# Rotated self attention in transposed layout, with merged weights, its own normalisation, and four unread products at its start

## The edit

The separate normalisation stage ahead of the attention goes; the attention normalises its own rows and turns them four tiles at a time. Four 128-row weights (queries, queries with their halves swapped, keys, keys swapped) give four products of 512 columns with features on partitions, so that the rotation is two multiplications with a bias and an addition on VectorE. The weights of values and output are multiplied into one at the start, the value bias goes through the output weight into one bias. The softmax's division is applied to the weighed rows. The weighing is made of 32 x 32 pieces. Many buffers are doubled, and scores and weighing of a block are issued among the products of the next one. At the start TensorE also issues four products of 512 columns whose results are not read.

```diff
+        wqk, wvt, wo, bqk, bv, bo = (W[n] for n in ("wqk", "wvt", "wo", "bqk", "bv", "bo"))
...
+        parts = [[sb(f"part{m}{n}", [P, WB]) for n in range(2)] for m in range(2)]
+        roped = [[sb(f"roped{m}{n}", [P, WB]) for n in range(2)] for m in range(2)]
+        v = [sb(f"v{n}", [P, TB, D]) for n in range(2)]
...
+        xt_ps = ps("xt_ps", [P, WB])
+        qk_ps = [ps(f"qk_ps{m}", [P, WB]) for m in range(4)]
+        v_ps, sc_ps, o_ps = ps("v_ps", [P, TB, D]), ps("sc_ps", [P, 512]), ps("o_ps", [P, TB, P])
...
+            def merge_weights():
+                nc.tensor.matmul(o_ps[:, 0, :], wvt[:, :], wo[:, :], start=True, stop=True)
+                nc.tensor.matmul(o_ps[:, 1, :], bv[:, 0:1].broadcast_to([P, P]), wo[:, :], start=True,
+                                 stop=True).then_inc(s["merged"], 1)
+
+            def turn_rows(i):
+                pe.wait_ge(norms.xn_dve, stage * NBLK + i + 1)
+                pe.wait_ge(norms.xn_act, stage * NBLK + i + 1)
+                wait(pe, s["xnt_ready"], i)
+                for t in range(TB):
+                    last = nc.tensor.transpose(xt_ps[:, t * P:(t + 1) * P], XN[:, TB * i + t, :], con["ident"])
+                last.then_inc(norms.xt_ready, 1)
+
+            def project(i, m):
+
+                if m == 0:
+                    pe.wait_ge(s["xnt_ready"], i + 1)
+                wait(pe, s["turned"], 4 * (i - 1) + m + 1)
+                nc.tensor.matmul(qk_ps[m][:, :], wqk[:, m, :], XNT[:, group(i)], start=True,
+                                 stop=True).then_inc(s["qk_mm"], 1)
+
+            def values(i):
...
+                for t in range(TB * i, TB * i + TB):
+                    last = nc.tensor.matmul(v_ps[:, t % TB, :], XNT[:, t * P:(t + 1) * P], wvo[:, :], start=True,
+                                            stop=True)
...
             def weigh(i):
+                pe.wait_ge(s["p_turned"], i + 1)
                 pe.wait_ge(s["v_ready"], i + 1)
...
                 for t in range(TB):
+                    for r in quads:
+                        last = nc.tensor.matmul(o_ps[r, t, :], prT[i % 2][r, t, :], v[i % 2][r, t, :], start=True,
+                                                stop=True)
                 last.then_inc(s["o_mm"], 1)
...
+            merge_weights()
+            for n in range(4):
+                nc.tensor.matmul(qk_ps[n][:, :], wqk[:, n, :], XNT[:, group(n)], start=True, stop=True)
+            turn_rows(0)
             for i in range(NBLK):
+                project(i, 0)
+                project(i, 1)
+                if i:
+                    score(i - 1)
+                project(i, 2)
+                project(i, 3)
+                values(i)
                 if i + 1 < NBLK:
+                    turn_rows(i + 1)
+                if i:
+                    weigh(i - 1)
+            score(NBLK - 1)
+            weigh(NBLK - 1)
...
             place(0)
+            nc.scalar.activation(table[:, 1:2], con["positive"], ACT.Exp, scale=-1.0)
             for i in range(NBLK):
+                values(i)
+                if i + 1 < NBLK:
+                    place(i + 1)
+                if i:
+                    scaled(i - 1)
                 exponentials(i)
...
+            for i in range(NBLK - 1):
+                pool.wait_ge(s["xb_ready"], 1)
+                pool.wait_ge(s["o_scaled"], i + 1)
+                xb = X[:, i * TB:(i + 1) * TB, :]
+                nc.gpsimd.tensor_tensor(xb, o_rows[:, :, :], xb, ALU.add).then_inc(s["x_updated"], 1)
...
+            nc.vector.tensor_tensor(X[:, :, :], X[:, :, :], bias[:, :].unsqueeze(1).broadcast_to([P, T, D]),
+                                    ALU.add).then_inc(s["xb_ready"], 1)
+
+            def rope(i, m):
+
+                a = 2 * m
+                for n, angle in enumerate(("cos", "sin")):
+                    dve.wait_ge(s["qk_mm"], 4 * i + a + n + 1)
+                    wait(dve, s["k_roped" if m else "q_roped"], i)
+                    nc.vector.scalar_tensor_tensor(
+                        parts[m][n][:, :].rearrange("p (b q) -> p b q", q=S),
+                        qk_ps[a + n][:, :].rearrange("p (b q) -> p b q", q=S), bqk[:, a + n:a + n + 1],
+                        angles(angle, m), ALU.add, ALU.mult).then_inc(s["turned"], 1)
+                dve.wait_ge(s["turned"], 4 * i + a + 2)
+                wait(dve, s["scored"], i - 1)
+                nc.vector.tensor_tensor(roped[m][i % 2][:, :], parts[m][0][:, :], parts[m][1][:, :],
+                                        ALU.add).then_inc(s["k_roped" if m else "q_roped"], 1)
...
+            for i in range(NBLK):
+                rope(i, 0)
+                if i:
+                    maximum(i - 1)
+                rope(i, 1)
+                if i:
+                    probabilities(i - 1)
+                if i > 1:
+                    statistics(i - 2)
+            i = NBLK - 1
+            maximum(i)
+            statistics(i - 1)
+            probabilities(i)
+            dve.wait_ge(s["o_mm"], NBLK)
+            dve.wait_ge(s["rsum_ready"], NBLK)
+            for t in range(TB):
+                last = nc.vector.scalar_tensor_tensor(X[:, TB * i + t, :], o_ps[:, t, :], rsum[i % 2][:, t:t + 1],
+                                                      X[:, TB * i + t, :], ALU.mult, ALU.add)
+            last.then_inc(s["x_updated"], 1)
+            statistics(i)
...
-        layernorm_stage(nc, norms, "n4", X, XNT, con)
         rope_attention(nc, cx, norms, "a1", X, XNT, con, W["a1_"])
```

More of the change, by code:

```diff
@@ L1395, in rope_attention @@
     sem = lambda n: cx.enter_context(nc.semaphore(f"{name}_{n}"))
-    names = ("xb_ready", "xs_ready", "qkv_mm", "qk_ready", "v_ready", "cos_done", "swap_done", "roped",
-             "qkT_mm", "qkT_copied", "scored", "max_ready", "bias_ready", "exp_done", "rsum_ready", "probs_ready",
-             "pT_ready", "spread", "o_mm", "o_copied", "out_mm", "x_updated")
+    names = ("merged", "wvo_ready", "bias_ready", "xb_ready", "xnt_ready", "qk_mm", "turned", "q_roped", "k_roped",
+             "v_mm", "v_ready", "scored", "max_ready", "exp_done", "rsum_ready", "p_turned", "o_mm", "o_scaled",
+             "x_updated")
     s = {n: sem(n) for n in names}
@@ L1401, in rope_attention @@
     NBLK = T // TB
-    HALF = D // 2
+    WB = TB * P
+    stage = norms.stages
+    norms.stages += 1
     with ExitStack() as mem:
@@ L1405, in rope_attention @@
         ps = lambda n, sh: mem.enter_context(nc.psum_tensor(f"{name}_{n}", sh, F32))
[L1406 to L1420, removed]
+        wqk, wvt, wo, bqk, bv, bo = (W[n] for n in ("wqk", "wvt", "wo", "bqk", "bv", "bo"))
+        mv = sb("mv", [P, T, 2])
+        rvar, rstd, shift = sb("rvar", [P, T]), sb("rstd", [P, T]), sb("shift", [P, T])
+        table = sb("table", [P, 2])
+        XN = sb("rows", [P, T, D])
+        wvo, bias = sb("wvo", [P, D]), sb("bias", [P, D])
+        parts = [[sb(f"part{m}{n}", [P, WB]) for n in range(2)] for m in range(2)]
+        roped = [[sb(f"roped{m}{n}", [P, WB]) for n in range(2)] for m in range(2)]
+        v = [sb(f"v{n}", [P, TB, D]) for n in range(2)]
+        nmax, sums, rsum = ([sb(f"{k}{n}", [P, TB]) for n in range(2)] for k in ("nmax", "sums", "rsum"))
+        pr, prT = ([sb(f"{k}{n}", [P, TB, S]) for n in range(2)] for k in ("pr", "prT"))
+        o_rows = sb("o_rows", [P, TB, D])
+        xt_ps = ps("xt_ps", [P, WB])
+        qk_ps = [ps(f"qk_ps{m}", [P, WB]) for m in range(4)]
+        v_ps, sc_ps, o_ps = ps("v_ps", [P, TB, D]), ps("sc_ps", [P, 512]), ps("o_ps", [P, TB, P])
         block = mem.enter_context(nc.Block())
+        quads = [slice(S * b, S * b + S) for b in range(BT)]
+        group = lambda i: slice(i * WB, (i + 1) * WB)
+        angles = lambda n, m: con[n][:, m * S:(m + 1) * S].unsqueeze(1).broadcast_to([P, WB // S, S])
         @block.tensor
@@ L1427, in _ @@
             W["wait"](pe)
-            def project(i):
-                pe.wait_ge(s["xs_ready"], i + 1)
-                wait(pe, s["v_ready"], i)
[L1432 to L1444, removed]
+            def merge_weights():
+                nc.tensor.matmul(o_ps[:, 0, :], wvt[:, :], wo[:, :], start=True, stop=True)
+                nc.tensor.matmul(o_ps[:, 1, :], bv[:, 0:1].broadcast_to([P, P]), wo[:, :], start=True,
+                                 stop=True).then_inc(s["merged"], 1)
@@ L1446, in score @@
+            def values(i):
+                if i == 0:
+                    pe.wait_ge(s["wvo_ready"], 1)
+                wait(pe, s["v_ready"], i)
+                for t in range(TB * i, TB * i + TB):
+                    last = nc.tensor.matmul(v_ps[:, t % TB, :], XNT[:, t * P:(t + 1) * P], wvo[:, :], start=True,
+                                            stop=True)
+                last.then_inc(s["v_mm"], 1)
             def score(i):
-                pe.wait_ge(s["qkT_copied"], i + 1)
+                pe.wait_ge(s["q_roped"], i + 1)
+                pe.wait_ge(s["k_roped"], i + 1)
@@ L1448, in score @@
```

(159 more changed lines are left out.)

5 lines of the change are left out of this document (removed).

## What the kernel has to compute

```python
x = x + _L1_attn_ref(_layernorm(x), ...)

def _L1_attn_ref(x, w_qkv, b_qkv, w_o, b_o, ...):
    qkv = x @ w_qkv.T + b_qkv
    Q, K, V = jnp.split(qkv, 3, axis=-1)
    Q, K = (_rope(Q), _rope(K))   # [x1*cos - x2*sin, x1*sin + x2*cos]
    ...
    logits = jnp.einsum('bqd,bkd->bqk', Q, K) * scale + attn_bias
    attn = jax.nn.softmax(logits, axis=-1)
    attn_out = jnp.einsum('bqk,bkd->bqd', attn, V)
    return attn_out @ w_o.T + b_o
```

## Baseline

| what | us |
|---|---|
| median of 3 runs | 1136.65 |
| the profiled execution's own time | 1137.67 |
| its span | 1135.9 |
| busy in it: PE, PEld | 919.1, 791.6 |
| busy in it: DVE, ACT, POOL | 787.8, 638.2, 653.8 |
| mean granted TensorE clock, share of full speed | 0.910 |
| from 898.50 to 970.47 us: PE, DVE, ACT, POOL busy | 34.16, 38.71, 14.28, 18.30 |
| the same stretch: granted clock | 0.70 |

### One profiled run, no edit

How to read it: one execution, slowest core, us unless ns; L and a number is a source line. 1 busy time by engine, 2 the same in 40 slices (tenths; PEclk the granted TensorE clock), 3 DMA queues, 4 the chain that set the end, 5 groups by cost and what they waited for, 6 DMA issues and landing times. The chain is left out here.

```text
span 1135.9 us, 39968 instructions
## 1 busy us (share of the span) xinstructions
PE 919.1 (81%) x14428; PEld 791.6 (70%) x14429; DVE 787.8 (69%) x1782; ACT 638.2 (56%) x2010; POOL 653.8 (58%) x717
## 2 busy tenths in 40 slices
PE   2799999999689999796993899998999445549983
PEld 1678877788578889654992788787877334439872
DVE  6678788878677777653647688887888664566544
ACT  2788988888534444342422788888888321214330
POOL 4888888888222222134752888888887132027772
PEclk9899999999899999976996899999999776559996
DMA  7111111110400000010125110111110000101124
GB/s 225 35 26 39 37 31 25 37 37 2 168 2 1 0 0 0 1 38 14 49 77 220 44 37 24 37 37 30 26 37 3 2 1 1 37 17 49 51 47 134
DMA packets 24521, 47.67 MB, mean 42 GB/s; under 512 B 4800, under 2 KB 16576, under 8 KB 23808
## 3 DMA queue, kind: packets, MB, share of 16 engines
q1 hardware_dynamic: 20480, 38.56, 11.3%
q0 software_dynamic: 3968, 8.13, 2.6%
HBM read 39.47 MB, written 7.21 MB: 41 GB/s over the span
## 5 line engine op out<-in xcount | busy, mean ns | idle before, releaser
L428 ACT ACTIVATE x_probs<-x_sc,x_nmax 128x257 f32<-128x257 f32 x512 | 236.0, 474 | 66.8 <-DVE x_nmax L495 64.3
L572 PE MATMUL x_sc<-x_kt,x_qbd 128*128 128x257 f32 x1024 | 252.5, 390 | 4.3 <-ACT x_probs L428 2.8
L503 DVE STREAM_TRANSPOSE x_probsT<-x_probs 128x512 f32<-128x512 f32 x256 | 179.5, 701 | 82.5 <-ACT x_probs L428 79.3
L572 PEld LDWEIGHTS x_sc<-x_kt,x_qbd 128*128 128x128 f32 x1024 | 179.2, 191 | 39.0 <-ACT x_probs L428 13.4
L495 DVE TENSOR_REDUCE x_nmax<-x_sc 128x2 f32<-128x514 f32 x256 | 164.8, 673 | 22.9 <-PE x_sc L572 22.2
L307 POOL TENSOR_TENSOR x_qbd<-x_qt,consts 128x512 f32<-128x512 f32 x128 | 136.1, 1063 | 41.5 <-DVE x_qt L449 11.1
L408 ACT COPY cross_vb<-x_vs 32x512 f32<-32x512 f32 x192 | 117.4, 611 | 3.2
L591 PE MATMUL x_oacc<-x_probsT,cross_vb 128*32 128x32 f32 x8192 | 98.0, 199 | 11.2 <-DVE x_probsT L503 10.5
L428 ACT ACTIVATION_READ_ACCUMULATOR x_probs<-x_sc,x_nmax 128x1 f32 x512 | 103.9, 203 | 0.0
L1226 POOL DMA_INDIRECT f_rows<-inbox,source x62 | 63.8, 1030 | 69.4 <-POOLq L962 48.5
L558 PE MATMUL x_pj<-cross_ctx_hl,cross_whi 128*128 128x258 f32 x256 | 81.6, 340 | 25.9 <-POOL cross_ctx_hl L204 23.9
(11 more groups left out here) (227 smaller groups left out, 1847.8 us busy)
## 6 DMA issues: line engine op xcount, KB each, us to landing
cross_ctx_raw<-in_ctx SPq DMA_DIRECT2D x64, 258.0 KB, 3.8
w<-in_f_w SPq DMA_DIRECT2D x1, 3456.0 KB, 12.9
w<-in_f_w SPq DMA_DIRECT2D x1, 3072.0 KB, 10.6
inbox<-rows SPq DMA_DIRECT2D x2, 1024.0 KB, 4.5
rows<-f_outbox SPq DMA_DIRECT2D x8, 256.0 KB, 4.1
w<-in_f_w SPq DMA_DIRECT2D x1, 1728.0 KB, 18.6
w<-in_f_w SPq DMA_DIRECT2D x1, 1536.0 KB, 13.9
x<-in_x SPq DMA_DIRECT2D x2, 512.0 KB, 4.6
```

The source lines that it names most:

```text
L428: nc.scalar.activation(probs[q][:, j, :], sc[j // 2][:, j % 2, 0:KV], ACT.Exp, bias=nmax[q][:, j:j + 1], accum_out=sums[q][:, j:j + 1]).th ...
L503: nc.vector.transpose(probsT[q][:, 2 * h:2 * h + 2, :], probs[q][:, 2 * h:2 * h + 2, 0:256]).then_inc(s["p_transposed"], 1)
L572: last = nc.tensor.matmul(sc[j // 2][:, j % 2, 0:KV], qbd[p][:, b, G * j:G * (j + 1), :], KT[p][:, b, 0:KV], start=True, stop=True)
```

## Expected

The prediction took the old stage to be bound by a chain through the engines, none full. It summed 9 + 4 x 7 + 9 = 46 us in place of 80.3, 34 us less, giving 1103 us, range 1093 to 1114.

## Measured

Change in run time: -3.3%.

The changed kernel took 1100.16 us (median of 4 runs, 1099.56 to 1100.95), the kernel before 1137.43 us beside it (4 runs). The ratio is 0.9667, 95% interval 0.9639 to 0.9694: 37.3 us faster. In the profiled executions the spans are 1135.9 and 1097.8 us, 38.1 us apart.

The account below looks back on a forecast made before the run.

Parts of the forecast that it names:

- No engine full, one chain: Old stage, 80.3 us: a four-tile block takes about 16 us going round a chain through VectorE, TensorE and GpSimd.
- Two blocks at once: Attention stage after the change: two blocks in work at once, estimated at 7.5 to 8 us a block.
- 9 us in front: Stage start: statistics and rows as before, with bias addition (2.3 us) and unread products holding the first turn; about 9 us.
- 4 x 7 us of blocks: Middle of the stage: four blocks entered at 7 us each, because the first weighs nothing.
- 9 us behind: Stage end, behind the last block: 8 to 10 us, entered as 9.
- 7.5 to 8 us a block: Changed stage's blocks: estimated length of each, the chain from project to weigh included.
- TensorE was forecast busy for 7 to 9 us a block: TensorE per block at full clock: projections about 3.8 us, values 0.9, plus transposes, scores and weighing; 7 to 9 in all.
- VectorE was forecast busy for some 6 us: VectorE per block: four 512-column products at 0.69 us, two additions, about 1.7 us of maxima, transposes and statistics; some 6.
- The unread products: TensorE at stage start: four products begin at the low clock, end near 896.3 us and help hold the first turn.
- The other side: Whole stage: clock stays low, weighing products don't overlap, TensorE needs some 17 us a block; near 1143 us; slower: chance 0.02.

## Afterwards

### Why the prediction was right

The prediction said 1103 us, 1093 to 1114; it was 1100.16. Point by point:

**The cause.** The stage went from 80.3 to 42.4 us, and that is the whole gain. Its main part is that the chain each block runs through got shorter. With the changed kernel's blocks put one after another, so that the products, rotation, scores, softmax and weighing of a block are all issued ahead of the next block's products, it still took only 1109.67 us against 1137.43, its stage 50.2 us: 30.1 of the 37.9 us need no overlap of two such chains. From the other side, the kernel before with three links of its chain shortened took 1111.04 us, its stage 55.1 us: 25.2 of the 37.9. The three links are GpSimd's spreading of the weights (alone 6.8 us of the stage), GpSimd's cosine product that stalled VectorE (alone 7.9), and the low TensorE clock (alone 6.3); each of these prices is read from one trace and uncertain by some 2 us. That kernel leaves work out; the changed one still multiplies by the cosine, but on VectorE, beside TensorE's products. The remaining 4.9 us between those two kernels were not split: they hold the merged output weight, the missing turn of queries and keys, the own normalisation and another order on VectorE, less the cosine and a lower clock (0.84 against 0.93). Overlap of two blocks gave the last 7.9 us, a part of it by keeping the clock up.

**No engine full, one chain.** The prediction read the 16 us block as a chain through VectorE, GpSimd and TensorE and not as the load of one engine. This held: each single link that was taken out shortened the middle block by about its own price or somewhat more (without the spreading 2.2 us for an operation of 1.94, at the full clock 2.2 us for weighing, turn and output that are together 2.3 shorter, without the cosine product 2.8 us for sine products that are 2.2 shorter). One link it didn't name: in the kernel before VectorE worked on the next block between a block's exponentials and their division, which waited 3.3 us (from 930.43 to 933.75 us). Only putting VectorE's instructions in another order there was not tried, so no run shows how much of the gain that alone would give.

**Two blocks at once.** The prediction put overlap first and didn't price the shorter chain apart from it. The sum was right for both together, but as an explanation this was the weak step. Two blocks were in work in the kernel before too. Blocks in turn at the full clock take 9.1 us, so overlap takes off 2.0 us a block, and the shorter chain with the higher clock 7.1 (16.2 to 9.1).

**The size of a block and of the ends.** Forecast were 9 us in front, 4 x 7 us of blocks, 9 us behind. Measured were 8.84 us to the first rotation (892.59 to 901.43), 26.38 us from there to the last block's maximum (927.81), and 7.16 us behind it. The front was right; the blocks were sized 1.6 and the end 1.8 us too long, and that is nearly all of the 3.6 us by which the stage was missed. That the blocks came so near is in part luck: the prediction's own estimate was 7.5 to 8 us a block, and it entered 7 because the first block weighs nothing, which excuses one weighing (1.07 us) and not a shorter block four times. With its estimate the sum is 48 to 50 us and the time 1104 to 1106, also in its range. A middle block took 7.08 us. TensorE was forecast busy for 7 to 9 us a block; it was 6.62 us, as the 32-row pieces of the weighing overlap (1.07 us for all 32 instructions), and it now bounds the block. VectorE was forecast busy for some 6 us; it was 4.74 and 5.50 us in the two middle blocks, with 0.75 us for each product sized at 0.69.

**The unread products.** The prediction had them run 6 us into the stage and hold the first turn together with the bias addition. The first turn did begin behind them, 6.40 us into it. But the bias addition, which is VectorE's, doesn't hold the turn, and the delay costs nothing: without the unread products the kernel took 1100.01 us. The first turn then came 3.45 us earlier, the first block's products ran mostly at the low clock (6.56 us instead of 3.70), the turn itself took 1.11 us instead of 0.60, and the block's maximum came 16.77 us into the stage instead of 16.85. The raised clock and the delay cancel.

**The other side.** The way to a slower kernel, a low clock throughout and weighing pieces in sequence, wasn't taken: the middle blocks ran at a granted clock of 1.00, and the weighing's pieces overlapped.

### What to carry to other kernels

When no engine is busy for even two thirds of a period, add up the links of the chain before thinking of more overlap: here a helper engine's short operation on the chain cost its full length, and one beside the chain cost as much by stalling its neighbour. Then test the shorter chain and the overlap apart by putting the same instructions in sequence; here that kernel showed that four fifths of the gain need no overlap. Warming products at the start of a stage pay only if the work behind them isn't held up by as much as the clock gives back; here they gave nothing (1100.16 us with them, 1100.01 without).

### What the hardware showed that was not expected

VectorE and GpSimd stalled each other. In the kernel before's first block the first sine product took 0.69 us, and the second 2.84: it began at 903.35 us, while GpSimd's product ran (902.79 to 905.64), and ended 0.55 us behind that. With GpSimd's product gone, all eight took 0.68 to 0.69. In the other direction GpSimd's spreading took 1.94 us while VectorE added two operands in SBUF beside it, and 1.05 us in the last block with VectorE idle:

```profile
934.67 1.94 POOL L1536 TENSOR_TENSOR a_pbd<-a_prT,consts 128x512 f32<-128x512 f32 x1 [1.39 <-DVE a_prT L1590]
962.60 1.05 POOL L1536 TENSOR_TENSOR a_pbd<-a_prT,consts 128x512 f32<-128x512 f32 x1 [9.75 <-DVE a_prT L1590]
```

So some 0.9 us of the spreading's 1.94 was a stall too. The Trainium skill, SBUF — State Buffer, "Who interferes with whom", calls the port pair that the two engines share an exclusive lock, and says that a VectorE instruction with two inputs in SBUF contends with a GpSimd instruction that reads SBUF. This case's trace agrees. The same section says that a VectorE instruction with at most one SBUF input, outside the two-port modes, doesn't contend; the changed kernel's rotation reads one operand from PSUM, and its pair took 1.61 us with GpSimd's addition beside it (at 914.27 us) as without (at 901.43).

TensorE lost its clock although it stood still for no more than 2.0 us at a time. With the changed kernel's blocks in turn it was busy 6.49 of 9.09 us in the first full block at a clock of 1.00, and stood 1.98 us before each weighing and about 0.6 us before the scores. The next block's weighing then ran at 0.50:

```profile
905.51 1.08 PE L1482 MATMUL a_o_ps<-a_v,a_prT 32*32 32x128 f32 x32 [1.98 <-DVE a_prT L1612]
914.60 1.93 PE L1482 MATMUL a_o_ps<-a_v,a_prT 32*32 32x128 f32 x32 [1.98 <-DVE a_prT L1612]
```

The same work of the later blocks took 10.66 and 11.82 us, at 0.84 and 0.71. The Trainium skill, TensorE: Matmul & The Clock Gate, "What's actually happening", says that the throttled clock is the default and that activity releases it; the unread products in the kernel before agree, which raised the stage's clock from 0.69 to 0.89.

One trace doesn't tell when the clock comes up. Behind the same 16 transposes (3.67 us at 0.50) and the same pause, the kernel before's first products took 2.82 us at a clock of 1.00 in its own trace, and 4.38 and 4.47 us at 0.64 and 0.63 in the traces without the cosine product and with TensorE kept busy, which differ from it only later. No run here shows why.
